# Mask products in strips or halves, and layer 1 by pairs of tiles

## The edit

The mask product of a tile is cut by columns of its weights: into four strips of 32 in layers 0 and 2, into two halves of 64 in layer 1, each written to its own partitions of the bank. It stays whole (128) in the groups of tiles around which the tail and the head have products on all 128 columns. In layer 1 the groups are pairs of tiles in place of fours, and the sums that follow a pair's masks are those of the pair two before; `s_main` counts pairs there.

```diff
+GROUP = (QUAD, 2, QUAD)
+LAG = (1, 2, 1)
-LAGQ = 1
+MASK_COLS = (32, 64, 32)
...
+        def summed(l, b, j):
+
+            if j < 0:
+                l, b, j = (l, b - 1, j + NT) if b else (l - 1, NB - 1, j + NT)
+            return group(l, b, j // GROUP[l]) + 1
...
-                if j % QUAD == 0 and not (l == 0 and b == 0 and j < TS):
-                    act.wait_ge(s_main, quad(l, b, j // QUAD) - 1)
+                if j % GROUP[l] == 0 and not (l == 0 and b == 0 and j < TS):
+                    act.wait_ge(s_main, summed(l, b, j - TS + GROUP[l] - 1))
...
+            def mask_cols(l, j, head, tail):
+
+                n = GROUP[l]
+                first = j // n * n - 1
+                whole = []
+                if tail:
+                    whole += [T_TURN, T_HT, T_OUT, T_OUT + 2] + [T_OUT + 4] * (l < 2)
+                else:
+                    whole += range((NT + 2) // 3)
+                if head:
+                    whole += [T_FOLD, T_HEADT, T_ROWS]
+                return P if any(first <= t < first + n for t in whole) else MASK_COLS[l]
...
+                m, o = divmod(j, MT)
+                edge = half_block(nt[:, par, m, :], m, o)
                 if on_act:
 
-                    nc.tensor.matmul(et, onesb[:, :], mrow[:, par, :], start=False, stop=False,
-                                     skip_group_check=True)
-                m, o = divmod(j, MT)
-                nc.tensor.matmul(et, nbig[:, :], half_block(nt[:, par, m, :], m, o), start=False, stop=True,
-                                 skip_group_check=True).then_inc(s_z, 1)
+                    for c in range(0, P, cols):
+                        nc.tensor.matmul(et[c:c + cols, :], onesb[:, c:c + cols], mrow[:, par, :], start=False,
+                                         stop=False, skip_group_check=True, tile_position=(0, c))
+                for c in range(0, P, cols):
+                    mm = nc.tensor.matmul(et[c:c + cols, :], nbig[:, c:c + cols], edge, start=False, stop=True,
+                                          skip_group_check=True, tile_position=(0, c))
+                mm.then_inc(s_z, 1)
...
             def sums(l, b, k):
 
-                main(l, b, 2 * k)
-                mm = main(l, b, 2 * k + 1)
                 if l == 1:
-                    mm.then_inc(s_main, 1)
+                    main(l, b, k).then_inc(s_main, 1)
                 else:
-                    mm.then_inc(s_pair, 1)
+                    main(l, b, 2 * k)
+                    main(l, b, 2 * k + 1).then_inc(s_pair, 1)
                     denominators(l, b, k)
...
-                        mask_scores(l, b, t, par)
-                        if t % QUAD == QUAD - 1:
-                            k = t // QUAD - LAGQ
+                        mask_scores(l, b, t, par, mask_cols(l, t, head, tail))
+                        if t % GROUP[l] == GROUP[l] - 1:
+                            k = t // GROUP[l] - LAG[l]
```

More of the change, by code:

```diff
@@ L303, in den_blocks, with group @@
             return b if l == 0 else (l - 1) * NB + b
-        def quad(l, b, k):
-            return (l * NB + b) * (NT // QUAD) + k
+        def group(l, b, k):
+            return sum(NB * (NT // GROUP[i]) for i in range(l)) + b * (NT // GROUP[l]) + k
+        def summed(l, b, j):
+            if j < 0:
+                l, b, j = (l, b - 1, j + NT) if b else (l - 1, NB - 1, j + NT)
+            return group(l, b, j // GROUP[l]) + 1
         def started(l, b, j, on_act):
@@ L557, in sums_out @@
                 if l == 1:
-                    act.wait_ge(s_main, quad(l, b, NT // QUAD))
+                    act.wait_ge(s_main, group(l, b, NT // GROUP[l]))
                 else:
@@ L700, in wait_started, with mask_scores @@
                 pe.wait_ge(s_filla if on_act else s_fill, started(l, b, j, on_act))
-            def mask_scores(l, b, j, par):
+            def mask_cols(l, j, head, tail):
[9 more added lines that the diff above has]
+                return P if any(first <= t < first + n for t in whole) else MASK_COLS[l]
+            def mask_scores(l, b, j, par, cols):
                 on_act = j in ON_ACT[l]
                 et = eps[:, j % ES, :]
+                m, o = divmod(j, MT)
+                edge = half_block(nt[:, par, m, :], m, o)
                 if on_act:
-                    nc.tensor.matmul(et, onesb[:, :], mrow[:, par, :], start=False, stop=False,
-                                     skip_group_check=True)
-                m, o = divmod(j, MT)
-                nc.tensor.matmul(et, nbig[:, :], half_block(nt[:, par, m, :], m, o), start=False, stop=True,
-                                 skip_group_check=True).then_inc(s_z, 1)
+                    for c in range(0, P, cols):
[5 more added lines that the diff above has]
+                mm.then_inc(s_z, 1)
             def count_edges(l, b, m):
@@ L864, in body @@
                             elif tail:
-                                sums(l, b - 1, NT // QUAD + k)
+                                sums(l, b - 1, NT // GROUP[l] + k)
                         if tail:
@@ L892, in _ @@
                 blocks(body)
-                for k in range(NT // QUAD - LAGQ, NT // QUAD):
+                for k in range(NT // GROUP[l] - LAG[l], NT // GROUP[l]):
                     sums(l, NB - 1, k)
```

## The program it belongs to

```python
# layer 0
scores = (Wh @ a1)[:, None] + (We @ a2)[None, :]
e = jnp.where(scores > 0, scores, ALPHA * scores)
e = jnp.where(adj > 0, e, NEG_BIG)
attention = jax.nn.softmax(e, axis=1)
h_prime = attention @ entity_embs + item_embs          # then elu, residual, layer norm
...
# layers 1 and 2 (GDEP = 2), mask = adj > 0
e = jax.nn.leaky_relu(u + v.T + c, negative_slope=ALPHA)
scores = jnp.where(adj_mask, e, NEG_INF)
att = jax.nn.softmax(scores, axis=1)
h = ALPHA * x + (1.0 - ALPHA) * jax.nn.elu(att @ Wh)
# then concat(outs) @ mlp_w + mlp_b, residual, layer norm
```

## The kernel as it stood

| what | value |
|---|---|
| time, median of 3 runs | 3651.12 us (3648.79 to 3652.38) |
| the profiled execution | 3647.5 us, span 3645.6 us |
| TensorE busy | 3300.6 us, 91% of the span |
| VectorE busy | 2885.4 us, 79% |
| ScalarE busy | 2241.4 us, 61% |
| TensorE / VectorE / ScalarE busy in 300 to 1300 us (layer 0) | 956 / 840 / 695 us, granted clock 1.00 |
| the same in 1400 to 2400 us (mostly layer 1) | 900 / 860 / 668 us, granted clock 0.96 |
| the same in 2500 to 3500 us (layer 2) | 974 / 791 / 594 us, granted clock 1.00 |
| mask product `eps<-nt,nbig`, 3072 products | 924.5 us busy, 171.8 us of TensorE idle just before them, 143.0 of it ended by VectorE's scores |

### Its profile

How to read it: one execution, slowest core, us unless ns; L and a number is a source line. 1 busy time by engine, 2 the same in 40 slices (tenths; PEclk the granted TensorE clock), 3 DMA queues, 4 the chain that set the end, 5 groups by cost and what they waited for, 6 DMA issues and landing times. The chain is left out here.

```text
span 3645.6 us, 49985 instructions
## 1 busy us (share of the span) xinstructions
PE 3300.6 (91%) x18817; PEld 1077.3 (30%) x18961; DVE 2885.4 (79%) x5283; ACT 2241.4 (61%) x3933; POOL 117.3 (3%) x138
## 2 busy tenths in 40 slices
PE   1689999999999997999999999979999999999998
PEld 0323222322323233323232323224333233232322
DVE  5478888888888864889898989876887788778876
ACT  0356667766667673667676767654655665566555
POOL 0000000000000000000000000000000000000000
PEclk9989999999999997999999999988999999999999
DMA  8999999999999911121212121121112112111200
GB/s 256 284 356 346 332 332 336 330 340 340 334 331 337 317 67 58 60 100 59 100 65 94 69 96 70 61 110 44 60 63 84 68 54 82 66 68 54 82 31 6
DMA packets 414084, 578.19 MB, mean 159 GB/s; under 512 B 294402, under 2 KB 315010, under 8 KB 389266
## 3 DMA queue, kind: packets, MB, share of 16 engines
q1 hardware_dynamic: 409458, 564.40, 47.9%
q0 software_dynamic: 4384, 10.59, 1.0%
HBM read 430.10 MB, written 77.69 MB: 139 GB/s over the span
## 5 line engine op out<-in xcount | busy, mean ns | idle before, releaser
L553 ACT ACTIVATE prob<-eps,v2col 128x512 f32<-128x512 f32 x3072 | 1927.5, 689 | 971.7 <-PE eps L711 969.9
L1101 DVE SCALAR_TENSOR_TENSOR eps<-ua,v8col,cb 128x512 f32<-128x512 f32 x2800 | 1980.6, 754 | 487.0 <-ACT prob L553 477.3
L754 PE MATMUL acc<-prob,feat 128*64 128x512 f32 x6144 | 1514.9, 615 | 0.0
L711 PE MATMUL eps<-nt,nbig 128*128 128x512 fp8e4 x3072 | 924.5, 385 | 171.8 <-DVE eps L1101 143.0
L754 PEld LDWEIGHTS acc<-prob,feat 128*64 128x64 f32 x6144 | 379.5, 138 | 743.1 <-issue 492.8
L763 PE MATMUL den<-prob,ones 128*32 128x512 f32 x4096 | 545.8, 605 | 0.0
L711 PEld LDWEIGHTS eps<-nt,nbig 128*128 128x128 bf16 x3072 | 276.8, 100 | 861.7 <-DVE eps L1101 607.0
L940 DVE TENSOR_SCALAR mi<-stage 128x1024 uint8<-128x1024 int32 x512 | 352.1, 689 | 63.7 <-DMA stage<-in_adj_dram 63.5
L949 DVE TENSOR_SCALAR edges<-nt 128x2048 int32<-128x2048 int32 x192 | 234.3, 1220 | 32.7 <-PE misc L721 18.9
L721 PE MATMUL misc<-edges,oneh 128*32 128x512 fp8e4 x3072 | 192.6, 394 | 70.6 <-DVE edges L949 55.9
L763 PEld LDWEIGHTS den<-prob,ones 128*32 128x32 f32 x4096 | 80.6, 108 | 418.0 <-issue 418.0
(11 more groups left out here) (154 smaller groups left out, 1233.2 us busy)
## 6 DMA issues: line engine op xcount, KB each, us to landing
stage<-in_adj_dram SPq DMA_DIRECT2D x512, 512.0 KB, 6.2
nt<-nt_d SPq DMA_DIRECT2D x128, 1024.0 KB, 5.0
nt_d<-nt SPq DMA_DIRECT2D x64, 1024.0 KB, 7.1
ub<-u_d SPq DMA_DIRECT2D x48, 256.0 KB, 5.3
xy_d<-xin POOLq DMA_DIRECT2D x32, 256.0 KB, 3.0
xin<-xy_d SPq DMA_DIRECT2D x32, 256.0 KB, 2.9
nt<-mi SPq DMA_TRANSPOSE x256, 6.7
xin<-in_x_dram SPq DMA_DIRECT2D x16, 128.0 KB, 5.9
```

What stands on the lines that cost most here:

```text
L553: nc.scalar.activation(prob[:, j % TS, :], eps[:, j % ES, :], ACT.Exp, bias=v2col[:, j:j + 1]).then_inc(s_p, 1)
L711: nc.tensor.matmul(et, nbig[:, :], half_block(nt[:, par, m, :], m, o), start=False, stop=True, skip_group_check=True).then_inc(s_z, 1)
L754: mm = nc.tensor.matmul(acc[h:h + C, :], feat[:, l % 2, j, 0:C], prob[:, j % TS, :], start=(k == 0), stop=(k == NT // 2 - 1))
L1101: dv.scalar_tensor_tensor(eps[:, j % ES, :], ua[:, par, :], v8col[:, j:j + 1], cb[:, par, :], ALU.add, ALU.max).then_inc(s_fill, 1)
```

## On the chip

New time over old: 0.9739, so faster.

The kernel takes 3555.38 us (3554.03 to 3556.98, 4 runs) against 3651.18 us before (median of 4 runs): ratio 0.9739, 95% interval 0.9722 to 0.9755, 95.8 us less. The profiled execution's span is 3554.1 us against 3645.6.

The account below looks back on a forecast made before the run. TensorE was taken to bound the loop, with VectorE close behind in layer 1. Savings of 28 us (layers 0 and 2), 30 us (layer 1 passages) and 6 us (pairs) sum to 64 us, giving 3587 us, range 3550 to 3630.

Parts of the forecast that it names:

- TensorE bounds the loop: Whole loop: TensorE 97% busy in layer 2, 96% in layer 0, 90% in layer 1, where VectorE has 86%.
- A step between column tilings: On TensorE, going from products in one column tiling to products in another costs about 0.11 us.
- Strips and halves run at the rate of a whole product: Mask products: cutting costs nothing where scores are ready; four strips take 0.217 us, a whole mask 0.215.
- Layers 0 and 2: 37 us of steps: Layers 0 and 2: one of three tiling changes goes in each of 336 groups, 37 us, of which 28 kept.
- Layer 1, passages: 30 us: Layer 1: 14 fewer tiling changes a block, 0.135 us each, save 30 us over 16 blocks.
- Layer 1, pairs: 6 us: Layer 1: pairs halve a ready mask's wait behind sums (1.87 to 0.94 us), ending some VectorE waits, 6 us.
- The way to the other side: Late masks end some 0.1 us later; where five banks' circle sets pace, kernel ends near 3740 us; slower chance 0.07.

## Afterwards

### Why the prediction was right about the direction and the range, and which terms were off

The prediction was 3587 us, 3550 to 3630, faster; measured were 3555.38 us against 3651.18, near the lower end. The sum of 64 us fell a third short of 95.8: one term was far too small, another too large.

The main cause of the outcome is layer 1, the layer that got both halves and pairs: it went from 1027.6 to 957.0 us, 70.6 of the 91.5 us between the two profiled executions. Both parts of the change carry it, the pairs the larger share. With halves alone, in the old groups of four, layer 1 took 1004.7 us (22.9 less); with pairs two back alone, masks whole, 991.8 (35.8 less); with both 957.0, 12 us more than the two gains add up to.

- **TensorE bounds the loop, VectorE stands close behind in layer 1.** Right. TensorE was 90% busy in layer 1 before; after, TensorE is busy for 877 and VectorE for 874 of 957 us.
- **A step between column tilings costs about 0.11 us.** Right. From the start of the products with ones (`den`) to masks in the same strips 0.88 us pass, to whole masks 1.00. In layer 1 the way to a whole pair and back costs 0.26 us (1.55 us a pair with whole masks, 1.29 with halves). The Trainium skill (TensorEngine Tiling (Array Packing), Key Properties) says that a change of the tiling mode drains TensorE; the longer ways where the tiling changes agree with that.
- **Strips and halves run at the rate of a whole product.** Right: four strips take 0.215 us in a row of them, as one whole product does. The Trainium skill (TensorEngine Tiling (Array Packing), Gotcha 2) says that column tiling excludes the fast weight load; at 0.215 us either way no cost of that is to be seen here, where the loads overlap the products.
- **Layers 0 and 2: 37 us of steps, 28 kept because some groups wait for VectorE anyway.** Too high: 6.1 and 14.8 us, 20.9. In layer 2 a block fell from 71.9 to 71.0 us (between the same products of two blocks): nine of its eleven groups in strips became 0.11 us shorter. In layer 0 a steady block fell from 77.3 to 76.8 us only: five of its ten groups in strips became 0.11 us shorter, and the other five took as long as before, to 0.02 us. In three of those five TensorE waits for VectorE's scores, for longer than before; over the whole block these waits grew from 2.25 to 2.57 us. So the reason was right, and its size too small.
- **Layer 1, passages: 30 us.** Right in size: with both parts TensorE's busy time in layer 1 fell by 51.6 us, 19.3 of them in slow groups of sums (below), which leaves 32. But the time saved hangs on what stands beside it. Halves alone gave 22.9 us, some 10 of them by slow groups that did not come, and the wait for VectorE's scores grew by 12.2 us; with pairs already there, halves gave 34.8 us.
- **Layer 1, pairs: 6 us, "as VectorE has little room".** This is the step that failed: pairs two back alone gave 35.8 us, and going from fours to pairs with halves in place gave 47.7 (1004.7 to 957.0). Three things were missed. First, the clock: before, one group of sums in each of 15 blocks took 2.9 to 3.2 us in place of 1.87, at a granted clock of 0.57 to 0.64, behind four masks in a row that had waited for VectorE. By pairs two back, sums stand between late masks, the clock stays at 1.00 there, and the slow groups are gone. With halves alone they stayed in 9 of 15 blocks, and in that one execution a block with a slow group took some 1.6 us longer than one without. Second, the place: of the 35.8 us, 35.4 lie in tiles 48 to 55 of the 15 blocks, around those late masks (160.2 us before, 124.8 by pairs). Elsewhere what pairs of whole masks save and what they cost is even. VectorE did have room: it waited for exponentials to free its banks for 107.6 us in layer 1 before, and for 50.5 with both parts. Third, the distance of two pairs has a value of its own, to which the prediction gave none: with the sums one pair back, and halves, layer 1 took 991.8 us, 34.8 more. There TensorE waits for ScalarE to empty the sums of the block before (26.9 us against 6.7), and sums wait for the exponentials of their own pair; in tiles 48 to 55 the distance made no difference (122.8 us against 122.9).
- **The way to the other side: a late mask in two or four pieces ends some 0.1 us later and slows the circle of banks.** It did not come. A late mask takes 0.41 us as two halves, 0.40 as four strips and 0.39 whole.

What stays open: how much of the 35.4 us is the clock. If a slow group costs the kernel before what it costs with halves alone, 1.6 us, it is some 24 us over 15 blocks, by estimate; that the rest is waiting time which the sums between the late masks fill is likely, and not shown. Pairs one back with whole masks were not run, so the distance was parted from the size only with halves in place (34.8 us for the distance, 12.9 for the size).

### What to carry to other kernels

Look at what stands beside a product on TensorE, not only at the product: one in its neighbours' column tiling costs no passage, and where strips run at full rate, as they did here, a wide product can be cut for nothing. Where TensorE waits in fixed order for other engines, smaller groups, with consumers set far enough back, can be worth more than the passages (35.8 us alone against 22.9 here). Look for late products in a row first, and at the granted clock behind them: nearly all that pairs alone gained lay there. A saving on one engine has to be priced against the idle time of the next, by a kernel with each part alone.

### What the runs showed of the hardware that was not expected

- In the kernel before, the clock fell to about half (0.57 over the sums) with no idle gap over 0.75 us ahead of it: there stood four waits of 0.27 to 0.75 us, with single products between them. The same row of waits did not always go with it. With halves alone, in groups of four, one place with 0.47, 0.66, 0.73 and 0.26 us of waiting (busy for 1.38 of 3.10 us) was followed by sums at 1.00, and the place with the same waits in the next block (1.42 of 3.20 us) by sums at 0.50. Over the 15 blocks it was six to nine. What decides between them stays open.
- Products in the two column halves did not start in the program's order. With halves, pairs and the sums one pair back, halves of masks are recorded as started before the last products of the sums that stand ahead of them in the program. Timeline of TensorE in that kernel:

```profile
1920.27 0.74 PE L780 MATMUL acc<-prob,feat 128*64 128x512 f32 x2
1920.70 0.38 PE L736 MATMUL eps<-nt,nbig 128*64 128x512 fp8e4 x1
1920.85 0.59 PE L780 MATMUL acc<-prob,feat 128*64 128x512 f32 x1
1920.92 0.38 PE L736 MATMUL eps<-nt,nbig 128*64 128x512 fp8e4 x1
```

The program has the four products of a pair's sums in one piece and its masks in fours; here they alternate one by one. Why was not tested.
